# A 64-expert layer with two experts interleaved on the partitions: the broadcast of token weights with the expert copies outermost

### What is the reference?

```python
def _L1_ffn_ref(hidden_states, gate_w, gate_bias, We_gate, We_up, We_down, Ws_gate, Ws_up, Ws_down):
    B, S, H = (2, 256, 128)
    E, F, K = (64, 64, 8)
    ...
    tidx, tw = _gate(x, gate_w, gate_bias)      # 8 experts of each token, and their weights
    w_dense = jnp.zeros((T, E), tw.dtype).at[jnp.arange(T)[:, None], tidx].add(tw)

    def body(acc, ws):
        wg, wu, wdn, cw = ws
        hmid = jax.nn.silu(x @ wg) * (x @ wu)
        return (acc + cw[:, None] * (hmid @ wdn), None)
    y, _ = jax.lax.scan(body, jnp.zeros_like(x), (We_gate, We_up, We_down, w_dense.T))
    shared = jax.nn.silu(hidden_states @ Ws_gate) * (hidden_states @ Ws_up) @ Ws_down
    return y + shared
...
x = x + _L1_ffn_ref(_layernorm(x, axis=-1), ...)
```

### What does the change do?

The hidden units of a chunk are put in another order: partition p holds unit p // 2 of expert p % 2 of the pair, where it held unit p % 64 of expert p // 64. The gate, up and down weights are laid out for this on the host. The source of the broadcast then repeats the pair of rows 64 times, with the copies outermost, where it repeated each row 64 times, with the expert outermost. The number of DMAs, their bytes, the rows of 2 KB and all instructions of the engines stay.

```diff
                     rows = bass.AP(tensor=scratch.tensor, offset=scratch.offset + 2 * c * NB * P + g * 512,
-                                   ap=[[NB * P, 2], [0, E], [1, 512]])
+                                   ap=[[0, E], [NB * P, 2], [1, 512]])
                     sp.dma_start(share[:, i % CRING, :], rows).then_inc(landed[i % CRING], 16)
...
     for n in ("gate", "up"):
 
-        w["L1_ffn"][n] = np.concatenate([a["L1_ffn_We_" + n].transpose(1, 0, 2).reshape(P, -1), a["L1_ffn_Ws_" + n],
+        paired = a["L1_ffn_We_" + n].reshape(32, 2, P, 64).transpose(2, 0, 3, 1)
+        w["L1_ffn"][n] = np.concatenate([paired.reshape(P, -1), a["L1_ffn_Ws_" + n],
                                          np.zeros((P, 64), np.float32)], 1)
-    w["L1_ffn"]["down"] = chunks(np.concatenate([a["L1_ffn_We_down"].reshape(-1, P), a["L1_ffn_Ws_down"],
+    w["L1_ffn"]["down"] = chunks(np.concatenate([a["L1_ffn_We_down"].reshape(32, 2, 64, P).transpose(0, 2, 1, 3).reshape(-1, P), a["L1_ffn_Ws_down"],
                                                  np.zeros((64, P), np.float32)]))
```

### Where does the old version spend its time?

How to read it: one execution, slowest core, us unless ns; L and a number is a source line. 1 busy time by engine, 2 the same in 40 slices (tenths; PEclk the granted TensorE clock), 3 DMA queues, 4 the chain that set the end, 5 groups by cost and what they waited for, 6 DMA issues and landing times. The chain is left out here.

```text
span 3691.1 us, 64027 instructions
## 1 busy us (share of the span) xinstructions
PE 3054.8 (83%) x22740; PEld 2102.2 (57%) x22756; DVE 2143.7 (58%) x5356; ACT 1259.8 (34%) x2534; POOL 823.9 (22%) x1184
## 2 busy tenths in 40 slices
PE   7586797899997676667589949988899888799998
PEld 6365564478774222222168839953499756555555
DVE  2376553489864323232256647829875456578885
ACT  3132233255442111111045525530144313365554
POOL 1365541000041000000000020016510154243432
PEclk9898798899998888888789969989999858899999
DMA  1100000000001111111100010000000000000000
GB/s 41 46 2 27 1 2 1 4 1 0 36 38 40 50 50 50 50 50 50 50 29 0 1 66 6 5 8 0 1 0 0 4 0 33 2 1 1 1 1 12
DMA packets 25320, 70.06 MB, mean 19 GB/s; under 512 B 1536, under 2 KB 6160, under 8 KB 23568
## 3 DMA queue, kind: packets, MB, share of 16 engines
q1 hardware_dynamic: 25104, 67.17, 4.9%
HBM read 65.57 MB, written 1.59 MB: 18 GB/s over the span
## 5 line engine op out<-in xcount | busy, mean ns | idle before, releaser
L1774 DVE TENSOR_TENSOR L1f_h<-L1f_h,L1f_share 128x512 f32<-128x512 f32 x128 | 88.6, 692 | 483.9 <-DMA L1f_share<-shares 483.9
L1627 PE MATMUL L1f_y<-L1f_h,weights 128*128 128x512 f32 x264 | 183.0, 782 | 216.5 <-DVE L1f_h L1774 216.5
L1666 ACT ACTIVATE L1f_gate<-L1f_gate_ps 128x512 f32<-128x512 f32 x132 | 78.8, 597 | 518.1 <-PE L1f_gate_ps L1614 517.9
L1627 PEld LDWEIGHTS L1f_y<-L1f_h,weights 128*128 128x128 f32 x264 | 46.2, 214 | 344.4 <-DVE L1f_h L1774 330.7
L2593 POOL TENSOR_TENSOR L3f_spots<-L3f_spots,L3f_value 128x256 bf16<-128x256 bf16 x256 | 168.6, 694 | 260.8 <-DVE L3f_spots L2751 260.8
L2705 ACT ACTIVATE L3f_expd<-L3f_A,L3f_offset 128x512 f32<-128x512 f32 x256 | 161.9, 684 | 136.0 <-PE L3f_A L2613 136.0
L2769 DVE SCALAR_TENSOR_TENSOR L3f_gated<-L3f_B,L3f_expd 128x1024 f32<-128x1024 f32 x128 | 156.7, 1224 | 66.8 <-ACT L3f_expd L2705 57.6
L1614 PE MATMUL L1f_gate_ps<-zT,weights 128*128 128x512 f32 x264 | 177.5, 762 | 0.0
L1616 PE MATMUL L1f_up_ps<-zT,weights 128*128 128x512 f32 x264 | 159.1, 689 | 0.2 <-DVE L1f_h L1763 0.2
L2613 PE MATMUL L3f_A<-weights,L3f_simsT 64*128 64x512 f32 x512 | 145.8, 644 | 6.1 <-ACT L3f_expd L2705 5.9
L2239 PE MATMUL L2f_values_up<-weights,L2f_values_src 128*128 128x512 f32 x256 | 128.1, 628 | 19.2 <-POOL L2f_values_src L2209 9.9
(11 more groups left out here) (681 smaller groups left out, 7599.4 us busy)
## 6 DMA issues: line engine op xcount, KB each, us to landing
L1f_share<-shares SPq DMA_DIRECT2D x128, 256.0 KB
weights<-in_w_L_ffn SPq DMA_DIRECT2D x1, 6432.0 KB, 19.3
weights<-in_w_L_ffn SPq DMA_DIRECT2D x1, 4644.0 KB, 13.7
weights<-in_w_L_ffn SPq DMA_DIRECT2D x1, 2837.0 KB, 9.5
weights<-in_w_L_attn SPq DMA_DIRECT2D x1, 2244.5 KB, 8.4
weights<-in_w_L_attn SPq DMA_DIRECT2D x1, 2112.0 KB, 7.6
weights<-in_w_L_ffn SPq DMA_DIRECT2D x1, 1996.0 KB, 8.0
weights<-in_w_L_xattn SPq DMA_DIRECT2D x1, 1890.0 KB, 7.1
```

Source lines behind the costliest of these rows:

```text
L1627: nc.tensor.matmul(Y[g % 2][:, :], w["down"][:, part(c)], h[:, (n - LAG) % RING, :], start=(c == 0), stop=(c == CH - 1)).then_inc(down_don ...
L1774: v.tensor_tensor(h[:, i % RING, :], h[:, i % RING, :], share[:, slot % CRING, :], ALU.mult).then_inc(h_ready, 1)
```

### What were the times without the change?

| | kernel before |
|---|---|
| time, median of 3 | 3691.65 us (3689.74 to 3691.86) |
| profiled execution, its own time | 3692.98 us |
| its span in the profile | 3691.1 us |
| busy in the span: PE, DVE, ACT, POOL | 83%, 58%, 34%, 22% |
| DMA | 70.06 MB, mean 19 GB/s |

### Faster or slower?

New time over old: 0.9041, so faster.

The changed kernel takes 3337.43 us (median; 3334.18 to 3338.85) against 3690.69 us (3689.70 to 3691.86) for the kernel before. The ratio is 0.9041, with a 95% interval of 0.9026 to 0.9057. It saves 353 us; the forecast was 3351 us in a range of 3332 to 3385.

What follows compares the result with a forecast made beforehand. The broadcast bounds the layer before, TensorE after: 322 us of products, about 13 of transposes and logits, 8 for ramps and borders make 343 against 681; saving 338 plus 3 gives 3691.65 - 341, about 3351 us, range 3332 to 3385.

Steps and rivals of the forecast that it cites:

- The limit was the broadcast: 64-expert layer: the token weights' broadcast, not an engine, limits; VectorE waited 483.9 us for it in 128 waits.
- The split over the engines follows the outermost count: Token-weight broadcast: DMA engines follow the source's outermost count, 2 before and 64 after, so all 16 should share it.
- the strongest way to another outcome: Broadcast split does not follow the outermost count: time stays at 3691 us; within 0.2% got 0.04.
- TensorE is the next limit, at 0.86 us a product: 64-expert layer after the change: TensorE becomes the limit, one two-record product taking 0.86 us at full clock.
- the full clock from another dense stretch: TensorE in the layer: no throttling, since a dense stretch elsewhere ran at a granted clock of 1.00.
- The sum was 14 us too long: First to last down product: forecast 343 us after the change, against 681 us before.
- 322 us of products: TensorE after the first weighing: 121 gate/up pairs and 132 down products, 374 x 0.86 = 322 us.
- 13 us of transposes and logits: TensorE after the first weighing: about 13 us of transposes and logits added to the products.
- 8 us for ramps and borders of groups: TensorE in the layer: 8 us allowed for ramps and group borders.
- The first broadcast lands 3 us sooner: Start of the layer: 3 us saved by the first broadcast landing sooner, besides 338 us.
- 1 to 2 us, by the rate of a weight load: One 256 KB broadcast on 16 engines takes 1 to 2 us, less than a chunk's arithmetic; before, 5.2 us.
- a way to fail: 16 engines reading the same two rows are no faster than two: time stays at 3691 us; within 0.2% got 0.04.

### Why was the prediction right?

The main cause: the broadcast of the token weights, 256 KB for each of 128 chunks, ran on 2 of the 16 DMA engines because the outermost count of its source was 2, and it paced the layer at 5.34 us a chunk on average (256 KB at the measured 50 GB/s are 5.2 us). With 64 outermost it runs on 16, and TensorE paces the layer at 2.57 us a chunk. The layer's down products span 328.9 us instead of 681.0, and the launch takes 3337.4 us instead of 3690.7.

**The limit was the broadcast.** The prediction read this from VectorE's 483.9 us of waiting for it in 128 waits and from 50 GB/s at a share of 13.1% of 16 DMA engines, 2.1 engines' worth. It holds: after the change the wait is 10.3 us, with the same instructions on every engine.

**The split over the engines follows the outermost count.** The prediction inferred this from the share of the engines and named its failure as the strongest way to another outcome. It is shown. In the old layout (each expert on 64 neighbouring partitions), with two DMAs per chunk, one for each expert's row, the launch took 3688.8 us with the 64 copies of the row written 2 x 32, 3355.0 us as 4 x 16, and 3332.1 us as 64. In the new, interleaved layout, with two DMAs and the copies written 2 x 32, it took 3689.6 us. The number of engines can be counted in the page, in the packets under 512 B. In the kernel before:

```profile
DMA packets 25320, 70.06 MB, mean 19 GB/s; under 512 B 1536, under 2 KB 6160, under 8 KB 23568
q1 hardware_dynamic: 25104, 67.17, 4.9%
```

The changed kernel has 3328 of them. The change adds 3328 - 1536 = 1792, which is 128 DMAs x 14: one small packet per DMA and engine, on 16 engines instead of 2. With two DMAs per chunk the same count forecast 1792 packets in all on 2 engines, 2304 on 4 and 5376 on 16, and all three came out to the packet. The Trainium skill, page DMA: Bandwidth & Descriptors, section "Why a DMA increments its semaphore by 16 and not by 1", states the rule: the number of engines is the largest one up to 16 that divides the slowest dimension larger than 1 of both access patterns. The same section says that each engine used ends with its own increment of the semaphore. The counts here agree, for a source's outermost count of 2, 4 or 64 against the 64 or 128 partitions of the destination.

**TensorE is the next limit, at 0.86 us a product.** This holds to the row: 2.57 us a chunk and 320.00 of 320 us busy, at a granted clock of 0.99. The prediction took the full clock from another dense stretch, whose granted clock was 1.00. In the kernel before, the clock was 0.85 over the same 320 us, in which TensorE was busy for 220.49 us.

**The sum was 14 us too long.** From the first to the last down product the forecast was 322 us of products, 13 us of transposes and logits and 8 us for ramps and borders of groups, 343 us; it was 328.9 us. Three terms were too large. The products are one gate/up pair fewer than taken, 120 pairs and 132 down products: 372 x 0.86 = 320 us. For the 13 us no row was given. In that stretch of the kernel before, the transposes and logits were busy 10.3 us, and even this is too much for the changed kernel: the four transposes of a group's activations took 434 ns each before and 273 ns after, and the busy time of a small matmul holds the time in which it overlaps with the next one. In the timeline of the kernel after, the four transposes of a group's activations stand between two products at full clock (start, busy time), and so do the eight records of a group's logits:

```profile
1190.09 0.60 PE L1581 MATMUL L1f_Z<-ident,L1f_z 128*128 128x128 f32 x4
...
1190.53 1.02 PE L1614 MATMUL L1f_gate_ps<-zT,weights 128*128 128x512 f32 x2
```

```profile
1195.68 1.00 PE L1588 MATMUL L1f_L<-weights,zT 128*128 128x64 f32 x8
1196.52 1.08 PE L1614 MATMUL L1f_gate_ps<-zT,weights 128*128 128x512 f32 x2
```

From start to start the transposes take 0.44 us and the logits 0.84. With two more sets of four transposes a group costs about 2.2 us, and the three groups that fall into the stretch 6.5 us, not 13. The 8 us for ramps and borders, for which no row was given either, were 2.9: the ramp is the first 6.3 us after the engine's wait for the first broadcast, 1178.65 to 1184.94, in which four products were begun that take 3.4 us at full clock; from 1180 to 1500 us TensorE did not stand still at all. Put together, 320 + 6.5 + 2.9 = 329 us, as measured.

**The first broadcast lands 3 us sooner.** From issue to first weighing it was 1173.0 to 1180.1 and is 1173.8 to 1177.9, 7.1 and 4.1 us, as forecast.

**One broadcast takes 1.6 us on 16 engines.** The prediction said 1 to 2 us, by the rate of a weight load, and named as a way to fail that 16 engines which read the same two rows are no faster together than two. At the start of the layer six buffers are free and broadcasts queue up, so the trace shows the full rate. From 1176 to 1180 us:

```profile
DMA packets 351, 0.65 MB, mean 161 GB/s; under 512 B 36, under 2 KB 36, under 8 KB 351
...
q1 hardware_dynamic: 351, 0.65, 97.6%
```

256 KB at 161 GB/s are 1.6 us. Sixteen engines are thus 3.2 times as fast as two (50 GB/s), not eight times. It is enough, since one broadcast is asked for every 2.57 us, and the 3.5 us from its issue to its landing are hidden behind the ring of six buffers.

### What carries over to other kernels?

When a wait for a DMA paces a stage, multiply the DMA share by 16: a share of 0.13 in a stage whose queue always has work is the work of two engines out of 16, and then the outermost count of the source or destination is the first thing to read. Here the broadcast of two rows to 128 partitions was mended by putting its 64 copies outermost. Splitting it into one DMA per row, with the 64 copies left as one count, needs no change of layout and gave the same time (3332.1 and 3337.4 us, with overlapping intervals); split, but with the copies written 2 x 32, it gave nothing (3688.8 us). Size the gain by the next limit in line: with one DMA per row, 4 engines gave 3355 us and 16 gave 3332 us, because TensorE needs 2.57 us a chunk anyhow.

### What did the runs show of the hardware beyond that?

- The packets under 512 B count the engines of a transfer exactly: per broadcast DMA 2, 4 or 16 of them.
- Spread over 16 engines, the same 2 KB rows cost more engine time. From 1300 to 1400 us the hardware queue of the kernel before and then of the kernel after (packets, MB, share of 16 engines):

```profile
q1 hardware_dynamic: 2488, 4.99, 13.4%
```

```profile
q1 hardware_dynamic: 5404, 9.82, 33.4%
```

  Before, 13.4% of 16 engines for 4.99 MB are 43 us of engine time per MB; after, 54 us per MB. With two DMAs per chunk and 4 x 16 copies the share was 26.0% for 9.67 MB, 43 us again. When the queue of the kernel after is full, from 1176 to 1180 us, 97.6% for 0.65 MB are 96 us per MB.

  The added small packets are not the cause. With two DMAs per chunk and 64 copies outermost there were 1203 of them in the same 100 us, twice the 609 of the changed kernel, and the engine time was 53 us per MB, no more:

```profile
DMA packets 6026, 9.92 MB, mean 99 GB/s; under 512 B 1203, under 2 KB 1203, under 8 KB 6023
...
q1 hardware_dynamic: 6023, 9.88, 32.6%
```

  Nor is it alone that 16 engines are busy at once: a weight load of 2244.5 KB, which landed in 8.4 us, took 42 us of engine time per MB (5.0% of 16 engines in 120 us for 2.30 MB, from 280 to 400 us of the kernel before). It ran on 16 engines too, by its 16 small packets, and its others were of 8 KB and more:

```profile
DMA packets 156, 2.46 MB, mean 21 GB/s; under 512 B 16, under 2 KB 16, under 8 KB 16
...
q1 hardware_dynamic: 144, 2.30, 5.0%
```

  What is left is that many engines read the same one or two rows at once, or that many of them move pieces of 2 KB at once; no run parts the two. It cost nothing here, as the engines are idle for two thirds of the time.
